# A ViT layer with routed experts: the conversion of the next image pair is issued before the casts of a transposed tile instead of after them

**Profile.** The page is one execution under the profiler, slowest core; times in us unless marked ns, Lnnn a source line. Parts: engine busy times, 40 slices in busy tenths (PEclk is TensorE's granted clock), DMA queues, the critical chain, the costliest instruction groups (busy, mean ns, idle before and its releaser), DMA issues. The chain is left out here.

```text
span 4476.0 us, 119272 instructions
## 1 busy us (share of the span) xinstructions
PE 3840.9 (86%) x41326; PEld 2827.6 (63%) x41326; DVE 3591.8 (80%) x9897; ACT 3023.5 (68%) x9620; POOL 1092.2 (24%) x1496
## 2 busy tenths in 40 slices
PE   3888888888888888888888888988888888886998
PEld 2666666666666666666666666666666666664776
DVE  4888888888888888888888888888888888885665
ACT  2777766767777777667677777776676677772343
POOL 0222222222222222222222222222222222221222
PEclk7999999999999999999999999999999999997999
DMA  5122221111111222211111112222211111125664
GB/s 182 41 52 52 52 52 48 46 47 48 44 31 47 52 52 52 52 49 47 46 47 47 29 47 52 52 52 52 50 47 47 47 47 29 47 49 190 214 226 161
DMA packets 254292, 292.98 MB, mean 65 GB/s; under 512 B 69289, under 2 KB 236755, under 8 KB 244098
## 3 DMA queue, kind: packets, MB, share of 16 engines
q1 hardware_dynamic: 230242, 214.47, 18.6%
q10 hardware_dynamic: 4608, 38.73, 2.7%
q0 software_dynamic: 18912, 32.58, 2.1%
HBM read 127.06 MB, written 43.10 MB: 38 GB/s over the span
## 5 line engine op out<-in xcount | busy, mean ns | idle before, releaser
L864 ACT ACTIVATE p_s<-bank,smin 128x128 f32<-128x128 f32 (+1 forms) x6144 | 1821.5, 375 | 185.1 <-DVE smin L945 165.6
L945 DVE TENSOR_REDUCE smin<-bank 128x3 f32<-128x384 f32 (+1 forms) x2048 | 1135.6, 554 | 220.3 <-PE bank L722 191.7
L742 PE MATMUL bank<-ident_s,p_s 128*128 128x128 f32 (+1 forms) x6144 | 882.4, 253 | 28.1 <-DVE pt_f L950 7.9
L717 PE MATMUL bank<-masks_s,mask_id_s 128*128 128x384 f16 (+1 forms) x2048 | 676.0, 330 | 30.7 <-DVE qt_f L916 16.4
L742 PEld LDWEIGHTS bank<-ident_s,p_s 128*128 128x128 f32 (+1 forms) x6144 | 599.8, 142 | 137.4 <-issue 103.5
L722 PE MATMUL bank<-stacks_f 128*128 128x256 f16 (+3 forms) x4096 | 680.6, 247 | 0.0
L891 POOL TENSOR_TENSOR w_s<-o_raw 128x192 f32<-128x192 f32 (+1 forms) x512 | 307.0, 600 | 1157.4 <-DVE o_raw L938 1157.4
L248 PE MATMUL bank<-zt,wqkv_s 128*128 128x394 f16 x1920 | 397.6, 366 | 213.8 <-PEq L1008 161.5
L950 DVE TENSOR_TENSOR pt_f<-bank,pt_f 128x384 f16<-128x384 f32 x1024 | 552.7, 540 | 0.0
L855 ACT CAST pt_f<-bank 128x384 f16<-128x384 f32 x1024 | 510.8, 499 | 0.0
L722 PEld LDWEIGHTS bank<-stacks_f 128*128 128x128 f16 (+1 forms) x4096 | 431.4, 105 | 123.5 <-issue 0.7
(11 more groups left out here) (130 smaller groups left out, 6377.5 us busy)
## 6 DMA issues: line engine op xcount, KB each, us to landing
stacks_f<-qt_f SPq DMA_DIRECT2D x768, 73.9 KB, 2.1
stacks_f<-kt_f SPq DMA_DIRECT2D x1536, 36.9 KB, 2.1
wx_t<-wx_d SPq DMA_DIRECT2D x36, 1344.0 KB
x_raw<-x_t_dram ACTq DMA_DIRECT2D x32, 1182.0 KB
rec_t<-rec_d SPq DMA_DIRECT2D x36, 678.0 KB, 4.2
rec_d<-fill_s SPq DMA_DIRECT2D x5, 678.0 KB, 4.1
stacks_f<-w_dram SPq DMA_DIRECT2D x2, 1536.0 KB
wx_d<-w_s SPq DMA_DIRECT2D x8, 384.0 KB
```

What stands on the lines that cost most here:

```text
L717: nc.tensor.matmul(ps, mask_id_s[:, 0:rows], masks_s[:, m0:m0 + HU * kn], start=True, stop=False)
L742: mm = nc.tensor.transpose(turned[:, j * rows:j * rows + rows], p_slot(u)[:, k0:k0 + 128], ident_s[0:rows, 0:rows])
L864: ins = nc.scalar.activation(p_slot(s)[:, j * kn:j * kn + kn], bank[s % SR][0:rows, j * kn:j * kn + kn], ACT.Exp, scale=-1.0, bias=smin[0: ...
L945: nc.vector.tensor_reduce(least, ps, AX_X, ALU.min).then_inc(S["min_ready"], 1)
```

**Old kernel.**

| what | value |
|---|---|
| time, median of 3 | 4476.66 us (4475.92 to 4477.89) |
| profiled execution, its own time | 4477.89 us |
| span of its trace | 4476.0 us |
| mean granted TensorE clock | 0.968 |
| TensorE busy | 3840.9 us (86%) |
| VectorE busy | 3591.8 us (80%) |
| ScalarE busy | 3023.5 us (68%) |
| GpSimd busy | 1092.2 us (24%) |

**Computes.**

```python
h = tok_ref(x, W_proj, b_proj)                      # patches (768) @ W_proj.T + bias
h = concatenate([cls_tok, h], axis=1)               # 64 x 197 x 192
h = h + attn_ref(layernorm(h), wq, wk, wv, wo, w_gate, w_up)
h = h + ffn_ref(layernorm(h), gate_w, gate_b, gate_center, w1, b1, w2, b2)

def attn_ref(x, ...):
    for e in range(4):                              # 12 heads of 16, window of 64
        q, k, v = x @ wq[e].T, x @ wk[e].T, x @ wv[e].T
        o = softmax(mask(q @ k.T / 4)) @ v
        outs.append(o @ wo[e].T)
    fused = concatenate(outs)
    return silu(fused @ w_gate.T) * (fused @ w_up.T)

def ffn_ref(x, ...):
    expert = argmax(softmax(x @ gate_w + gate_b - gate_center))
    return (gelu(x @ w1[expert] + b1[expert]) @ w2[expert] + b2[expert])
```

**Change tried.** In the loop over the projections on ScalarE, the wait for the raw patches and their conversion to `x_s` stood behind `high_of`, the two casts of the transposed z2. They now stand ahead of it, directly behind ScalarE's part of the same projection: `PB` and `AT_Z2_OUT` are both 6. Nothing else changes; the number of instructions and all waits are the same.

```diff
@@ -838,11 +838,12 @@
                         act.wait_ge(S["proj_mm"], n + 1)
                         nc.scalar.activation(proj_target(n, 0), proj_src(n), ACT.Copy,
                                              scale=proj_scale(n)).then_inc(S["proj_hi"], 1)
+                        if n == PB:
+
+                            act.wait_ge(x_in, 16 * i + 32)
+                            nc.scalar.copy(x_s[:, 0], x_raw).then_inc(S["x_hi"], 1)
                         if n == AT_Z2_OUT:
                             high_of(act, 6, zt2, "z2t_mm", "z2t_hi")
-
-                            act.wait_ge(x_in, 16 * i + 32)
-                            nc.scalar.copy(x_s[:, 0], x_raw).then_inc(S["x_hi"], 1)
                     act.wait_ge(S["x_lo"], 1)
                     act.dma_start(x_raw, x_t[(i + 2) % STEPS]).then_inc(x_in, 16)
                     for s in range(PIPE):
```

**Forecast.** It took TensorE's in-order projections, not VectorE, to bound the stage after the change. A 2.05 us delay less 1.33 us swallowed leaves 0.7 us; 32 times that, 23 us, on 4476.7 gives 4500 us, range 4486 to 4514.

**After the run.** Slower: a run takes 1.5% more time than it did.

| | before | after |
|---|---|---|
| time, median | 4476.88 us (4475.92 to 4477.89) | 4548.0 us (4537.58 to 4551.56) |
| span of the trace | 4476.0 us | 4535.8 us |
| mean granted TensorE clock | 0.968 | 0.958 |
| VectorE busy | 3591.8 us | 3545.3 us |
| TensorE busy | 3840.9 us | 3887.5 us |

The change makes the kernel slower by 1.5%: ratio 1.0151, 95% interval 1.0137 to 1.0166. The medians differ by 71 us, 2.2 us for each of 32 iterations.

The account below looks back on a forecast made before the run.

Parts of the forecast that it names:

- The casts and the logits come about 2.05 us later, and TensorE stands idle for about 1.9 us: Projection stage: x's 2.19 us conversion goes ahead of the zt2 casts; logits start near 1459.7 instead of 1457.63, in-order TensorE idles.
- GpSimd starts sooner, so VectorE's choice of the expert ends sooner, and the 1.33 us that TensorE waited later in the stage for VectorE are gone: Later in the stage: GpSimd starts 0.75 to 0.85 us sooner, VectorE's routing chain about as much, removing TensorE's 1.33 us wait.
- 0.7 us an iteration is left of the 2.05 us, 23 us in all: Projection stage: 1.33 us of the 2.05 us delay is swallowed, 0.7 us left; 32 iterations give 23 us.
- The next projection: Behind the batch after the logits: TensorE, not VectorE, sets its start, at 1466.1 instead of 1465.39.
- I see no later wait that takes it back: Up to the first scores: everything hangs on TensorE's projections through ScalarE and VectorE, so the 0.7 us stays lost.
- way to a greater loss, over 1 us an iteration: Behind TensorE's new idle time: a lower granted clock would cost over 1 us an iteration; slower than the range given 0.10.
- the upper end of the range: Whole kernel's time: 4514 us, top of the range 4486 to 4514 us held 8 times in 10.

**Why the prediction was wrong: the stage was read right, the clock behind the new wait was not.**

The main cause of the 71 us is TensorE's granted clock, lowered by a wait of 1.80 us that the change put ahead of the logits. With that wait filled by ten matmuls whose results nobody reads, and the logits as late as in the changed kernel, the kernel took 4503 us instead of 4548 us: 45 us. The other 26 us are plain delay, about 0.5 us an iteration (16 us), and low stretches (the clock at one half for 3.4 us) that remain late in some iterations.

- "The casts and the logits come about 2.05 us later, and TensorE stands idle for about 1.9 us": right. The logits came 2.04 us later in the stage that was read and 1.95 us by the median of the undisturbed ones, and the wait was 1.80 us.
- "GpSimd starts sooner, so VectorE's choice of the expert ends sooner, and the 1.33 us that TensorE waited later in the stage for VectorE are gone": right. Both came 0.70 us sooner in the stage, and the wait is gone. The small subtraction on VectorE, both of whose inputs lie in SBUF, fell from 2.28 us to 0.39 us; before and after the change it ended 0.03 us behind the end of GpSimd's 4.68 us subtraction, and with the logits two projections later it took 1.11 us and ended so too. The Trainium skill, "GPSIMD Engine Reference" (Specifications), lists GpSimd's SBUF interfaces as shared with VectorE, with contention for VectorE instructions that have two SBUF inputs. The trace agrees: VectorE's operations with an input in PSUM took 0.57 us with the same GpSimd instruction beside them, as they did without it.
- "0.7 us an iteration is left of the 2.05 us, 23 us in all": the mechanism was right, the size a little high. An iteration with no extra low stretch went from 122.82 to 123.26 us, 0.44 us. The term that was too high is the delay left over, and two readings make up the 0.26 us. The next projection was put at the end of the row of matmuls ahead of it, but in an unbroken run it starts 0.17 us before that end: five matmuls by themselves took 1.01 us, and five more in a run add 0.83 us (2.67 us for 15, 3.50 us for 20). And the stage from which the rows came reached its logits 0.09 us sooner than most.
- "I see no later wait that takes it back": right; what the stage had lost was still lost at the end of the iteration. But the step that failed is the one beside it: a lower clock after the new idle time was left out of the sum, as a "way to a greater loss, over 1 us an iteration". It came, in 13 of the 32 iterations of the traced execution. The trace before the change had a 1.33 us wait nearby with no low clock behind it, and a 5.21 us one with it at the top of every iteration; a wait of 1.8 us lies between, and that trace did not settle which it would be like. The time fell 34 us above the upper end of the range for this reason.
- What it cost: behind the wait the clock fell to one half for 3.4 us in 13 of 32 iterations, and 20 projection matmuls took 5.04 us instead of 3.41 us. In all 13 a second low stretch followed late in the iteration, at a weak spot of short matmuls where TensorE waits 0.62 us for VectorE, and in five more iterations one came there alone. Each costs about 1.64 us.
- Why only in some iterations: the instructions and the wait are the same in all of them. In four iterations in a row the low stretch began 4.9, 4.6, 4.4 and 4.1 us behind the conversion of x, and in the next there was none: the chip's changes of clock keep their own time, and the iteration drifts against them. The Trainium skill, "TensorE: Matmul & The Clock Gate" (Part 1: The HAM clock gate), calls the gate's watch over TensorE "free-running" and says that a kernel's start doesn't reset it. The trace agrees as to the iteration: its start doesn't reset it either, or the low stretch would stay at one place.
- Is it the iteration's length, and not the wait? Only in small part. The kernel before, with 0.31 us of VectorE work added at the end of each iteration, took 4490 us, 13 us more: 10 us of plain length and four late low stretches, none behind the logits. The low stretch at the top of its iterations began anywhere from 108.8 to 112.1 us behind the conversion of x, so the place against the clock's changes varied, and still none followed the wait of 1.33 us. What spared that wait before the change was not the place alone.
- Is it the early conversion of x as such? No. With the change kept and the logits moved behind two more projections, the wait was 0.17 us and the kernel took 4476 us, as before the change.

The weak spot late in the iteration is in both kernels. In the timeline of TensorE it begins behind this wait, before and after:

```profile
1546.46 0.25 PE L738 MATMUL bank<-ident_s,w_s 69*128 69x69 f32 x1 [0.62 <-DVE w_s L958]
```

```profile
1194.51 0.25 PE L738 MATMUL bank<-ident_s,w_s 69*128 69x69 f32 x1 [0.62 <-DVE w_s L959]
```

What makes it weak was not tried, and the wait alone is not enough: TensorE also waits 0.64 us for VectorE 33.5 us behind the conversion of x, and only two low stretches before the change and none after it followed there. Before the change one iteration in 31 had a low clock at the late spot. Its 122.82 us happened to keep nearly the same place against the clock's changes from one iteration to the next, and that place was a good one for most of the run; that this is why it was spared is read from the drift of the low stretches, and no run kept the length and moved the place alone. Why the changed kernel's executions differ by more (4537.58 to 4551.56 us) than those before (4475.92 to 4477.89 us) was not tried; it fits with a count of low stretches that varies.

**What to carry to other kernels.**

When a change trades one wait of TensorE for another, sum more than their difference: here a wait of 1.80 us halved the clock for the 3.4 us of work behind it, in 13 of 32 iterations. When a reordering on ScalarE delays something that TensorE waits for in its own order, look for work of TensorE that can go ahead of that wait; here moving the logits behind two more projections gave everything back. Compare iterations with and without a low stretch before a small difference in time is laid to the instructions: a gain of 0.73 us an iteration in the stage showed as no gain in the total.

**What the runs showed that was not expected.**

- A wait of 1.80 us was followed by a low clock in 13 of 32 iterations, one of 1.33 us a few us later in the stage in none of 32, in the kernel before and again in the one with a longer iteration.
- 320 matmuls whose results nobody reads made the changed kernel 45 us faster.
- The kernel whose logits came two projections later had a mean granted clock of 0.957 against 0.968 before, and the same time (4475.98 and 4477.89 us): the mean clock alone doesn't rank kernels. About half of the difference lies in the low stretch at the top, which is 6.8 us long in all of its iterations and 3.4 us in 18 of 32 before; before the change, iterations with either length took the same 122.8 us.
- Making each iteration 0.31 us longer, or 0.73 us shorter, went with 4 and with 15 late low stretches in 31 iterations instead of 1.
